# The PSUM banks of the wide attention stages, and where feed-forward products wait

### Which function is being tuned?

```python
def _L0_xattn_ref(x, context, g1, be1, wq1, ..., w_ff1, b_ff1, w_ff2, b_ff2):
    def cross_attention(x, ctx, wq, wk, wv, wo, bo):
        q = jnp.einsum('bne,ef->bnf', x, wq).reshape(B, N, HEADS, DHEAD).transpose(0, 2, 1, 3)
        k = ...   # ctx, wk
        v = ...   # ctx, wv
        scores = jnp.einsum('bhnd,bhmd->bhnm', q, k) * SCALE
        attn = jax.nn.softmax(scores, axis=-1)
        out = jnp.einsum('bhnm,bhmd->bhnd', attn, v)
        out = out.transpose(0, 2, 1, 3).reshape(B, N, HEADS * DHEAD)
        return jnp.einsum('bnf,fe->bne', out, wo) + bo
    def geglu_ff(x, w1, b1, w2, b2):
        h = jnp.einsum('bne,ef->bnf', x, w1) + b1
        a, gate = (h[..., :DFF], h[..., DFF:])
        return jnp.einsum('bnf,fe->bne', a * jax.nn.gelu(gate), w2) + b2
    x = cross_attention(layer_norm(x, g1, be1), layer_norm(x, g1, be1), wq1, wk1, wv1, wo1, bo1) + x
    x = cross_attention(layer_norm(x, g2, be2), context, wq2, wk2, wv2, wo2, bo2) + x
    return geglu_ff(layer_norm(x, g3, be3), w_ff1, b_ff1, w_ff2, b_ff2) + x
```

### Which lines change?

The wide run gets four banks: 6 and 7 (its places 0 and 1) and the row scores' banks 4 and 5 (places 2 and 3), and a fixed place for each product in place of the turn. A product in place 2 or 3 also waits until the row maxima of its period are taken; the row scores of the next period wait until both places have been read. In the feed-forward the quarters of the output product go to banks 0, 2, 1, 3; they begin when nine of ten chunks are done, with the wait for the tenth ahead of its own matmul; and the first chunk of the next sequence waits for two quarters in place of three.

```diff
+        QUARTER = (0, 2, 1, 3)
...
-            pe.wait_ge(s.sem("ot"), after(b, NF, NF))
+            pe.wait_ge(s.sem("ot"), after(b, NF, NF - 1))
             for t in range(TB):
                 for c in range(NF):
-                    last = nc.tensor.matmul(M.bank[t][:, 0:D], ...)
+                    if t == 0 and c == NF - 1:
+                        pe.wait_ge(s.sem("ot"), after(b, NF, NF))
+                    last = nc.tensor.matmul(M.bank[QUARTER[t]][:, 0:D], ...)
...
-                            bank = len(self.place) % len(banks)
+                            bank = self.choose(item[0], i)
                             self.place[item] = (bank, count[bank])
+                            self.period[item] = steps * n + i
                             count[bank] += 1
+                        self.upto[steps * n + i] = tuple(count)
...
+            def choose(self, name, u):
+
+                if name[0:2] in ("V0", "V1", "V2"):
+                    return {"V0": (2, 1), "V1": (3, 2), "V2": (2, 3)}[name[0:2]][int(name[3]) % 2]
+                if name[0:4] == "negm":
+                    return 3 if u in (2, 3, 4, 5) else 2 if u == 6 else 0
+                if name[0:3] == "mix":
+                    return 1 if u < 2 else 0
+                if name[0:3] == "den":
+                    return 0 if u < 2 else 1
+                if name[0] == "y":
+                    return 2
+                return {"Q": 0, "K": 1, "T0": 2, "T1": 3, "T2": 1, "C0": 2, "C1": 3}[name if name[0] in "TC" else name[0]]
+
+            def wait_free(self, pe, item, n):
+
+                Turns.wait_free(self, pe, item, n)
+                if self.place[item, n][0] >= 2:
+                    self.wait(pe, "max", min(4 * (self.period[item, n] + 2), 40 * self.N))
+
+            def wait_rows(self, pe, U):
+
+                for bank in (2, 3):
+                    self.wait(pe, f"free{bank}", self.upto[U - 2][bank] if U - 2 in self.upto else 0)
...
             if qb == 0:
                 r.wait(pe, "cast", 2 * U + 2)
+                r.wait_rows(pe, U)
...
                     elif b > s.first:
-                        pe.wait_ge(s.sem("ysum"), after(b, TB, j - 1))
+                        pe.wait_ge(s.sem("ysum"), b * TB - 2 + 2 * j)
...
-        runs = {0: WideRun("r0", stages[0:2], M.XB, 10, then=stages[2]), ...
+        runs = {0: WideRun("r0", stages[0:2], [M.bank[6], M.bank[7], M.bank[4], M.bank[5]], 10, then=stages[2]), ...
```

More of the change, by code:

```diff
@@ L344, in out_pe @@
             v, joined = V[s.name], s.follow if b + 1 == s.first + B else None
-            pe.wait_ge(s.sem("ot"), after(b, NF, NF))
+            pe.wait_ge(s.sem("ot"), after(b, NF, NF - 1))
             for t in range(TB):
                 for c in range(NF):
-                    last = nc.tensor.matmul(M.bank[t][:, 0:D], v["OT"][c][:, t * P:t * P + P], v["wo"][:, c, :], start=c == 0, stop=c == NF - 1)
+                    if t == 0 and c == NF - 1:
+                        pe.wait_ge(s.sem("ot"), after(b, NF, NF))
+                    last = nc.tensor.matmul(M.bank[QUARTER[t]][:, 0:D], v["OT"][c][:, t * P:t * P + P], v["wo"][:, c, :], start=c == 0, stop=c == NF - 1)
                     if joined and c == 4:
@@ L363, in out_dve @@
                 dve.wait_ge(s.sem("y"), after(b, TB, t + 1))
-                nc.vector.tensor_tensor(M.ysum[:, t % 2, :], M.bank[t][:, 0:D], M.bo_row[:, :], ALU.add).then_inc(s.sem("ysum"), 1)
+                nc.vector.tensor_tensor(M.ysum[:, t % 2, :], M.bank[QUARTER[t]][:, 0:D], M.bo_row[:, :], ALU.add).then_inc(s.sem("ysum"), 1)
                 dve.wait_ge(s.sem("ysum"), after(b, TB, t + 1))
@@ L380, in __init__ @@
                 self.sems, self.name, self.banks = {}, name, banks
-                self.place = {}
+                self.place, self.period, self.upto = {}, {}, {}
                 count = [0] * len(banks)
@@ L385, in __init__, with choose @@
                         for item in self.step_items(n, i):
-                            bank = len(self.place) % len(banks)
+                            bank = self.choose(item[0], i)
                             self.place[item] = (bank, count[bank])
+                            self.period[item] = steps * n + i
                             count[bank] += 1
+                        self.upto[steps * n + i] = tuple(count)
+            def choose(self, name, i):
+                return len(self.place) % len(self.banks)
             def sem(self, what):
@@ L1987, in gated_sync @@
             s.n_loads = n
-        runs = {0: WideRun("r0", stages[0:2], M.XB, 10, then=stages[2]), 3: Run("r3", stages[3:5], M.NX, 20, then=stages[5], led=True),
+        runs = {0: WideRun("r0", stages[0:2], [M.bank[6], M.bank[7], M.bank[4], M.bank[5]], 10, then=stages[2]), 3: Run("r3", stages[3:5], M.NX, 20, then=stages[5], led=True),
                 7: Run("r7", stages[7:8], M.NX, 20)}
```

### What did one profiled run look like?

The page is one execution under the profiler, slowest core; times in us unless marked ns, Lnnn a source line. Parts: engine busy times, 40 slices in busy tenths (PEclk is TensorE's granted clock), DMA queues, the critical chain, the costliest instruction groups (busy, mean ns, idle before and its releaser), DMA issues.

```text
span 3392.3 us, 39112 instructions
## 1 busy us (share of the span) xinstructions
PE 3226.7 (95%) x15478; PEld 1461.7 (43%) x15478; DVE 1737.1 (51%) x2568; ACT 1482.4 (44%) x1983; POOL 805.2 (24%) x620
## 2 busy tenths in 40 slices
PE   7999999999999999999999999999998999989997
PEld 3334344443434343444554344444443555643443
DVE  2645445454555555552223676777772222656664
ACT  3544444445454444441111555666662112326664
POOL 2535445444444444542000000000000000000000
PEclk9999999999999999999999999999999999989999
DMA  3000000000110000000000000000002001000000
GB/s 111 21 16 17 19 16 20 22 16 13 37 39 22 16 19 16 16 26 20 1 0 30 1 1 1 30 11 6 1 22 64 1 0 32 1 5 6 13 9 16
DMA packets 37285, 62.32 MB, mean 18 GB/s; under 512 B 7025, under 2 KB 24945, under 8 KB 36209
## 3 DMA queue, kind: packets, MB, share of 16 engines
q1 hardware_dynamic: 37104, 59.82, 5.9%
HBM read 57.19 MB, written 2.62 MB: 18 GB/s over the span
## 4 chain that ended last, share of the span: by engine, by line
PE 87%; ACT 6%; DVE 5%; issue 2%; POOL 0%; DMA 0%; ACTq 0%; DVEq 0%; POOLq 0%
PE bank L561 8%; PE bank L477 8%; PE bank L1555 8%; PE bank L1092 7%; PE bank L703 5%; PE bank L348 5%; PE bank L639 5%; PE bank L1025 4%; PE bank L1217 3%; PE bank L675 3%; PE bank L642 3%; PE bank L1242 2%; PE bank L1145 2%; PE bank L499 2%; DVE heads L1050 2%; PE bank L1560 2%
## 5 line engine op out<-in xcount | busy, mean ns | idle before, releaser
L510 DVE TENSOR_REDUCE heads<-bank 128x2 f32<-128x1024 f32 x320 | 392.3, 1226 | 658.5 <-PE bank L499 658.5
L1050 DVE TENSOR_REDUCE heads<-bank 128x1 f32<-128x512 f32 x960 | 597.9, 682 | 236.0 <-PE bank L1038 235.1
L547 POOL TENSOR_TENSOR heads<-heads,probs 128x1024 f32<-128x1024 f32 x160 | 389.2, 2433 | 12.5
L533 ACT ACTIVATE probs<-bank 128x1024 f32<-128x1024 f32 x320 | 327.7, 1024 | 129.7 <-PE bank L486 129.4
L543 POOL TENSOR_TENSOR heads<-probs 128x1024 f32<-128x1024 f32 x80 | 191.1, 2389 | 767.0 <-ACT probs L533 767.0
L477 PE MATMUL bank<-heads 64*128 64x512 f32 x1280 | 335.7, 602 | 0.1
L1025 PE MATMUL bank<-heads 32*128 32x512 f32 x1920 | 295.1, 625 | 25.2 <-ACT weights L1063 10.3
L561 PE MATMUL bank<-probs,values 128*64 128x512 f32 x1280 | 292.3, 598 | 8.9 <-ACT heads L650 4.4
L1555 PE MATMUL bank<-hT,weights 128*128 128x512 f32 x640 | 288.7, 601 | 5.6 <-DVE ysum L364 4.1
L1063 ACT ACTIVATE weights<-bank 128x1024 f32<-128x1024 f32 x236 | 228.7, 1021 | 93.5 <-PE bank L1025 91.4
L1038 PE MATMUL bank<-heads 32*128 32x512 bf16 x960 | 213.6, 386 | 27.0 <-DVE heads L1050 7.6
(11 more groups left out here) (205 smaller groups left out, 4765.4 us busy)
## 6 DMA issues: line engine op xcount, KB each, us to landing
heads<-in_wqk SPq DMA_DIRECT2D x40, 320.0 KB, 2.9
heads<-in_wqk SPq DMA_DIRECT2D x40, 256.0 KB, 2.6
weights<-in_L_xattn_w_ff SPq DMA_DIRECT2D x3, 1600.0 KB, 7.3
weights<-in_L_xattn_ff_w SPq DMA_DIRECT2D x3, 1600.0 KB, 7.4
ctx_in<-in_ctx SPq DMA_DIRECT2D x12, 384.0 KB, 3.6
weights<-in_L_xattn_qkv_q SPq DMA_DIRECT2D x2, 1632.0 KB, 7.6
weights<-in_L_xattn_wo SPq DMA_DIRECT2D x2, 1600.0 KB, 11.5
x_res<-in_x SPq DMA_DIRECT2D x4, 640.0 KB, 12.7
```

Of the source, the lines that this page charges most:

```text
L510: nc.vector.tensor_reduce(v["negm"][:, U % 2, qb, :].rearrange("p (g k) -> p g k", g=2)[:, :, 0], M.ROWS[:, :, :], AX.X, ALU.max, negate=T ...
L533: nc.scalar.activation(v["probs"][:, kb, :, :], M.COLS[kb % 2][:, :, :], ACT.Exp, scale=float(r.work[n][0].prm["dh"]) ** -0.5).then_inc(r. ...
L547: nc.gpsimd.tensor_tensor(ps, ps, pr[:, k, :, :], ALU.add).then_inc(r.sem("part"), 1)
L1050: nc.vector.tensor_reduce(v["negm"][:, tile, qb, 32 * h + at:32 * h + at + 1], r.bank_of(item, m)[:, :], AX.X, ALU.max, negate=True).then_ ...
```

### How long did it take before?

| what | before |
|---|---|
| time, median of 3 runs (lowest to highest) | 3395.97 us (3394.31 to 3396.9) |
| the profiled execution, its time and its span | 3394.05 us, 3392.3 us |
| TensorE busy in the span | 3226.7 us (95%) |
| mean granted TensorE clock | 0.991 |
| 60 to 1600 us (wide attentions): TensorE busy | 1490.98 of 1540 us |
| the same stretch: VectorE, ScalarE, GpSimd busy | 771.43, 694.52, 713.13 us |

### Did it help?

Run time went down by 1.7%.

The changed kernel takes 3335.57 us (median of 4 runs, 3334.24 to 3340.2) against 3395.97 us: 60.4 us less, a ratio of 0.9825 with a 95% interval of 0.9808 to 0.9842. The forecast was 3358 us in a range of 3347 to 3377 us.

The account below looks back on a forecast made before the run. TensorE was taken as the bound, busy 97% of the wide stretch, so only its bank waits could go: 27.7 + 3 + 3.5 + 4.1 = 38.3 us, giving 3357.7 us; predicted 3358 us, range 3347 to 3377 us.

Parts of the forecast that it names:

- their two waits: 16 value periods: first value product waits for the key product's copy, second for the transposed maxima's; 15.6 + 12.1 = 27.7 us removed.
- The new wait for the row maxima: Value periods: last maximum taken at 586.9 us, first value product at 590.1 us, so the wait is already over.
- the row scores' new wait: Start of each period: waiting for the last copies of the period before should be free; the mix, 3.65 us, lies between.
- The rival of the forecast: Sharing the row scores' banks costs 0.7 us in each of 80 periods, 56 us, ending at 3414 us; slower given 0.04.
- 3 us for the transposed maxima: Transposed maxima behind the inputs: they wait 4.7 us, of which 3 us counted as gain.
- 3.5 us for the mix: Mix waits 4.4 us; 3.5 us counted as gain.
- a wait left in period 7: Period 7: mix still needs the bank of the maxima that ScalarE copies late in its queue; counted gain 3.5 us.
- the first chunk's wait: Feed-forward: the first chunk's wait for the third quarter goes, 4.1 us gained.
- beginning with nine chunks: Feed-forward: starting the output product with nine chunks adds almost nothing, as transposes fill that time.

### Why the gain was foreseen, and why it was half as large again

**The main cause.** TensorE set the pace of the wide attentions, and it waited, mostly unseen in its own rows, for one of the two banks that all second-half products shared. With four banks and fixed places 79 of the 80 periods are shorter and the wide stages end 55.0 us earlier, of the 60.4 us measured; with the bank places alone the kernel is 56.5 us faster than before. Most of the rest comes from the two feed-forwards, which the changed kernel has 2.8 and 2.3 us shorter. No run kept two banks with other places, or took turns on four, so how much the number gives and how much the places is not shown. The places do matter: with four banks, but the transposed maxima in the mix's bank in periods 2 to 6, 38.9 us were lost again.

**The value products: right, and a little lucky in size.** The forecast took 27.7 us for their two waits from TensorE's rows. 2.4 us of that stood in the two value periods ahead of the first column scores. The 14 behind had 25.3 us in those rows and became 27.8 us shorter, so here too the rows fell short, by a tenth. The new wait for the row maxima was free, as argued: the last maximum is out 2.3 us before the first value product.

**That the row scores' new wait costs nothing: right.** The rival of the forecast had each period pay 0.7 us for sharing the row scores' banks. In the trace of waits the row scores wait only for the row maxima, as before (0.3 us in the matmuls' rows of the whole stretch, before and after); periods 0 to 7 all got shorter.

**The price of the other periods: the step that failed.** The forecast added 3 us for the transposed maxima and 3.5 us for the mix, from TensorE's rows of idle time, and took that table for the whole of the removable waiting. Period 7 gave 6.9 us, and periods 0 to 6, for which it had at most the mix's 3.5 us, gave 19.6 us. It also cut the mix's 4.4 us to 3.5 because of a wait left in period 7: that wait is there, 1.5 to 1.8 us in four sequences, but the mix's 4.4 us stood in 12 other periods, period 6 of each sequence and periods 2 to 5 of the first. The missing waits stood in another row: that of the weight load ahead of the product. A matmul's end is modelled, so a product that starts 0.75 in place of 0.52 us after transposes that count as busy for 0.60 us shows a gap too small to be listed, or none. The loads' rows named the waits: in 28 periods for VectorE's output sum, in 16 for the query copy ahead of an output product, and 16 times for the query or the key copy ahead of the last value products. With the turns put back in periods 0 to 6 alone these periods became 19.6 us longer, the kernel took 3353.5 us, 17.9 us more than the change, and TensorE's rows of waits grew by under 5 us. The waiting is also seen in the "busy" time: after the change TensorE is busy 19.5 us less for the same matmuls at the same clock. The Trainium skill, in Perfetto Trace Analysis, section Tensor Engine Instruction (MATMUL, LD_WEIGHTS), says that the end of a TensorE record is estimated from the instruction's size and an SBUF delay, and not observed. The rows here agree, as the same transposes count 0.60 us whether the next product follows after 0.52 or after 0.75 us.

**That TensorE wouldn't catch up: assumed, and shown.** With the transposed maxima put into the mix's bank in periods 2 to 6, so that the mix waits for ScalarE's copy, each period with an output product became 0.75 us longer, 0.74 us having been worked out from the trace, and the kernel took 3374.5 us, 38.9 us more. Here waits of a few tenths of a us were paid in full, though every engine but TensorE was half idle.

**The feed-forward: the right wait, at half its price, and most of it lost again.** The forecast counted 4.1 us for the first chunk's wait, again from TensorE's rows, and almost nothing for beginning with nine chunks. With the feed-forward part alone the two feed-forwards took 7.9 us less, 4.9 us of it in the second, at a granted clock of 1.00 before and after. There a sequence's first chunk begins 21.97 in place of 22.92 us after the start of the output product before it, 0.95 us less where the rows listed 0.7; the output product begins 0.28 us sooner after its first chunk, and 1.15 us sooner in the last sequence. The order of the quarters, the start with nine chunks and the shorter wait were not run one by one. Alone, the part measured 2.1 us less, with an interval that includes no gain: the untouched last stages took 7.6 us longer at a lower granted clock (0.96 against 0.97). In the changed kernel they took 2.0 us longer. The forecast had no term for this loss, and its cause stays open.

### What carries over to other kernels?

When TensorE is the bottleneck, price a removed wait from the distance between like points of two periods, one of which lacks the wait. The matmuls' rows gave a lower bound only, here 4.6 of 19.6 us in periods 0 to 6. The weight loads' rows find the waits but do not always price them: less the idle time that stays, the load of the mix gave the price (0.21 us for the output sum, 0.74 us for the maxima's copy), and that of the output product nearly three times the price (0.48 for 0.17 us). A table of idle time that sums to little does not show that little can be gained: look for products that share a bank with the one two before them and count them. The Trainium skill says in Perfetto Trace Analysis, section Matmuls, that independent groups should rotate through different banks so that the copy of one overlaps the next one's matmuls. This kernel did rotate, but over two banks, and in the traces that was not enough: the mix waited for the bank of the output product in 28 periods, as the transposes between them last only 0.53 us.

### What did the hardware show beside that?

The same 2815 matmuls of the last two stages took 530 us in the profiled executions of the two kernels with the old feed-forward, and 532 us once and 537 us three times in those of the kernels with the new one, at mean granted clocks of 0.97, 0.97 and 0.96. A change that ends earlier stages some us sooner can so be paid for behind them, though no work was moved there; what brings the lower clock wasn't tried.

Where the mix had nothing to wait for, its first weight load stood idle for 0.17 us, and a bank that came 0.2 us late moved that to 0.38 us: VectorE's output sum ended at 542.19 us and the load started at 542.24 us, 0.05 us later.
